# Position products of two attention pairs stacked on 128 rows

### What is the reference?

```python
q, k, v = qkv(groupnorm(x))                       # 12 heads of 16, 1024 positions
attn = einsum('bqc,bkc->bqk', q * 16 ** -0.5, k)
rel_h = einsum('bhwc,hkc->bhwk', r_q, Rh)         # Rh[h, k] = rel_pos_h[h - k + 31]
rel_w = einsum('bhwc,wkc->bhwk', r_q, Rw)
attn = softmax(attn + rel_h[:, :, :, :, None] + rel_w[:, :, :, None, :])
x = x + (attn @ v) @ proj_w + proj_b
```

### What was edited?

Two pairs ("a couple") are stacked in 64 rows, so that `q_parts` holds q high of two pairs over q low of two pairs, 128 rows. The tables get two planes: the high parts on all rows, the low parts on the upper 64. A line takes two products of 96 columns, one for each plane, where one of 192 columns took two lines' worth of rows before. GpSimd no longer repeats q nor centres x (VectorE does that). q is split in three pieces and not six. All value products stand behind the position products, the folding products ahead of them. Transfers take whole 4 KB lines, the first pair's h goes in two DMAs and not eight, and `place_w(1, 1)` no longer waits for pair 0's rows. The fillers that keep TensorE busy work on an idle tile of 128x128, in other numbers, the first of them without waiting for a load; four more stand ahead of the first scores. The adapters of layer 2 are made in pair 2 and not pair 1.

```diff
-LINES = BLOCK
-REL_UNITS = 2 * SIDE // (2 * LINES)
+LINES = 4
+REL_UNITS = 2 * SIDE // LINES
-CLOCK = ((7, 1, 3), (2, 1, 3))
+READY = 4
+CLOCK = ((22, 2, 4, READY), (5, 2, 4, READY))
+FILL = 128
-REL_BANKS = (0, 1, 2, 3, 6, 7)
+REL_BANKS = (0, 1, 6, 7, 2, 3)
-        self.q_parts = sb("q_parts", [QROWS, PAIRS, N], F32R)
+        self.q_parts = sb("q_parts", [128, COUPLES, N], F32R)
-        self.tables = sb("tables", [QROWS, 1 + 2 * TABLE], F32R)
+        self.tables = sb("tables", [128, 2, 2 * TABLE], F32R)
@@ place_first_h
-    for b in range(2):
-        for g in range(COLBLOCKS):
-            eng.dma_start(rows[:, :, bass.ts(2 * g + b, GRID // 2)], t.h_parts[part][b::2, 0, bass.ts(g, GRID // 2)].bitcast(F32)
-                          ).then_inc(S.h_first, 16)
+    rows = t.h_parts[part][0::2, 0, :]
+    eng.dma_start(t.q[0][MAIN + KROWS * part:MAIN + KROWS * (part + 1)].bitcast(F32), rows.bitcast(F32)).then_inc(S.h_first, 16)
@@ sync_layer
     place_w(0, 0)
-    sp.wait_ge(S.rows[0], 16 * rows_loads(0))
     place_w(1, 1)
-def centre_first(nc, pool, t, S):
-def repeat_q(nc, pool, t, S):
@@ tensor_layer
-            nc.tensor.matmul(t.banks[0][0:CH, 0:2 * CH], t.averages[:, 0, :], t.averages[:].rearrange("p a c -> p (a c)"),
-                             start=True, stop=True)
+            nc.tensor.matmul(t.banks[0][:, 0:FILL], t.idle[:], t.idle[:], start=True, stop=True)
-    value_unit(0)
-    value_unit(1)
+    if "fold" in hooks:
+        hooks["fold"]()
-        for i in range(LINES):
-            for b in range(2):
+        for j in range(2):
+            for i in range(BLOCK):
...
-                last = nc.tensor.matmul(dst, table_window(t, is_w, line, b), queries,
-                                        start=(i == 0 and b == 0), stop=(i == LINES - 1 and b == 1), skip_group_check=True)
+                for part in range(2):
+                    last = nc.tensor.matmul(dst, table_window(t, part, is_w, line), queries, start=(part == 0), stop=(part == 1),
+                                            skip_group_check=True)
-    value_unit(2)
-    value_unit(3)
-    if "fold" in hooks:
-        pe.wait_ge(S.v_taken, V_UNITS)
-        hooks["fold"]()
+    pe.wait_ge(W.wv_set, 2)
+    for u in range(V_UNITS):
+        value_unit(u)
+    pe.wait_ge(S.v_taken, 1)
+    keep_clock(clock[3])
@@ vector_layer
+    nc.vector.tensor_scalar(t.centred[:, 0, :], t.x[:, 0, :], t.means[:, 0:1], None, ALU.subtract).then_inc(S.centred0, 1)
```

More of the change, by code:

```diff
@@ L43 @@
 QPART = 2 * HD
-PARTS = 3
-QROWS = PARTS * QPART
+COUPLE = 2 * QPART
 W_HI = 2 * HD
@@ L59 @@
 V_UNITS = KTILES // 2
-LINES = BLOCK
-REL_UNITS = 2 * SIDE // (2 * LINES)
+LINES = 4
+REL_UNITS = 2 * SIDE // LINES
 TABLE_UNITS = REL_UNITS // 2
-LINE = PAIRS * SIDE
+LINE = PAIRS // 2 * SIDE
 HSPAN = SPAN - (VARIANTS - 1) * KROWS
@@ L75 @@
 INVERSE_HIGH = 1e20
-Q_SPLITS = PAIRS
+COUPLES = PAIRS // 2
+Q_SPLITS = COUPLES
 K_SPLITS = 2
 QK_SPLITS = Q_SPLITS + K_SPLITS
-CLOCK = ((7, 1, 3), (2, 1, 3))
+READY = 4
+CLOCK = ((22, 2, 4, READY), (5, 2, 4, READY))
+FILL = 128
 UNITS = [(n, oc) for n in range(NHALF) for oc in range(NC2)]
@@ L87, in rows_loads @@
 def rows_loads(p):
-    return 4 * (p // 2 + 1)
+    return 5 * (p // 2 + 1)
 def keys_loads(p):
-    return PARTS * (p // 2 + 1)
+    return 3 * (p // 2 + 1)
 def h_loads(p):
-    return 2 * ((p + 1) // 2)
+    return (p + 1) // 2
+H_FIRST = 16 * 2
 def output_rows(p, n):
@@ L128, in v_bank @@
 def v_bank(t, u):
-    return t.acc[u % 2][:, 0:2 * C]
+    return t.banks[REL_BANKS[u]][:, 0:2 * C]
 class WeightSemaphores:
@@ L227, in __init__ @@
         self.gaps_set = sem("gaps_set")
+        self.idle_set = sem("idle_set")
         self.folded = sem("folded")
@@ L258, in __init__ @@
         self.lora_b = sb("lora_b", [2 * (N // 128), 3, C])
-        self.table_rows = sb("table_rows", [QROWS, TABLE])
+        self.table_rows = sb("table_rows", [128, TABLE])
         self.averages = sb("averages", [CH, 2, CH])
         self.ident = sb("ident", [128, 128])
-        self.tables = sb("tables", [QROWS, 1 + 2 * TABLE], F32R)
+        self.tables = sb("tables", [128, 2, 2 * TABLE], F32R)
         self.eps = sb("eps", [CH, 1])
+        self.idle = sb("idle", [128, FILL])
         self.warm = sb("warm", [CH, 1])
@@ L297, in __init__ @@
         self.x_hi, self.x_lo = (self.q[0][0:CH, VARIANTS - NC2 + part] for part in range(2))
-        self.h_parts = [self.q[1][:, 1:VARIANTS].rearrange("p v e n -> p (v e n)")[:, GRID * PAIRS * part:GRID * PAIRS * (part + 1)]
-                        .rearrange("p (u n) -> p u n", u=PAIRS) for part in range(2)]
+        self.h_parts = [self.q[1][:, 1:VARIANTS].rearrange("p v e n -> p (v e) n")[:, COUPLES * part:COUPLES * (part + 1)] for part in range(2)]
         self.w_hi, self.w_lo = (self.split[0:CH, 2 * NC2 + part, 0:NC2 * 2 * C].rearrange("p (k n) -> p k n", k=NC2)
                                 for part in range(2))
[L302 to L305, removed]
+        self.w_parts = [self.split[:, COUPLES * part:COUPLES * (part + 1), :] for part in range(2)]
+        self.k_hi = [self.late[COUPLE:128, 0], self.late[:, 1]]
+        self.k_lo = [self.late[0:COUPLE, 0], self.late[:, 2]]
         self.onehot = self.divided[:, 0:KROWS * SIDE]
@@ L341, in lora_products @@
     for c in range(NC2):
-        last = nc.tensor.matmul(t.acc[0][0:CH, C * c:C * (c + 1)], t.lora_a[:, j, CH * c:CH * (c + 1)], t.lora_b[0:4, j, :],
+        last = nc.tensor.matmul(t.acc[1][0:CH, C * c:C * (c + 1)], t.lora_a[:, j, CH * c:CH * (c + 1)], t.lora_b[0:4, j, :],
                                 start=True, stop=True)
@@ L353, in add_adapters @@
             dst = t.w[:, c, C * j:C * (j + 1)]
-            nc.vector.scalar_tensor_tensor(dst, t.acc[0][0:CH, C * c:C * (c + 1)], LORA_SCALE, dst, ALU.mult, ALU.add
+            nc.vector.scalar_tensor_tensor(dst, t.acc[1][0:CH, C * c:C * (c + 1)], LORA_SCALE, dst, ALU.mult, ALU.add
                                            ).then_inc(W.lora_added, 1)
@@ L389, in split_value_weights, with own_table @@
     eng.wait_ge(W.wv_set, 2)
+def own_table(t, part, g):
+    return t.tables[QPART * g:QPART * (g + 1), part].rearrange("p (n a) -> p n a", a=2)[:, :, g % 2]
 def round_tables(eng, t, W, G):
@@ L395, in round_tables @@
     eng.wait_ge(G.gaps_set, 1)
-    eng.tensor_copy(own_tables(t), t.table_rows[:]).then_inc(W.table_hi, 1)
+    for g in range(128 // QPART):
+        eng.tensor_copy(own_table(t, 0, g), t.table_rows[QPART * g:QPART * (g + 1), :]).then_inc(W.table_hi, 1)
 def split_tables(eng, t, W):
[L401 to L404, removed]
@@ L407, in own_tables @@
[L407 to L416, removed]
-def place_first_h(eng, t, S, part):
-    rows = t.q[0][MAIN + KROWS * part:MAIN + KROWS * (part + 1)].rearrange("p v e n -> p (v e) n").bitcast(F32)
-    for b in range(2):
-        for g in range(COLBLOCKS):
-            eng.dma_start(rows[:, :, bass.ts(2 * g + b, GRID // 2)], t.h_parts[part][b::2, 0, bass.ts(g, GRID // 2)].bitcast(F32)
-                          ).then_inc(S.h_first, 16)
+    eng.wait_ge(W.table_hi, 128 // QPART)
@@ new lines, in split_tables, with table_window @@
+    for g in range(2):
+        eng.tensor_tensor(own_table(t, 1, g), t.table_rows[QPART * g:QPART * (g + 1), :], own_table(t, 0, g).bitcast(F32), ALU.subtract
+                          ).then_inc(W.table_set, 1)
+    eng.wait_ge(W.table_set, 2)
+def table_window(t, part, is_w, line):
+    first = 2 * ((TABLE_H if is_w else 0) + (SIDE - 1 - line) * (2 if is_w else 2 * VARIANTS))
+    return t.tables[:, part, first:first + 128]
+def place_first_h(eng, t, S, part):
+    rows = t.h_parts[part][0::2, 0, :]
+    eng.dma_start(t.q[0][MAIN + KROWS * part:MAIN + KROWS * (part + 1)].bitcast(F32), rows.bitcast(F32)).then_inc(S.h_first, 16)
@@ L431, in sync_layer @@
 def sync_layer(nc, sp, t, S, G, scratch, exact):
     def place_q(p, i):
-        sp.dma_start(t.q[i][0:W_HI, 0].bitcast(F32), t.q_parts[0:2 * QPART, p, :].bitcast(F32)).then_inc(S.rows[i], 16)
-        sp.dma_start(t.q[i][Q_LAST:MAIN, 0].bitcast(F32), t.q_parts[2 * QPART:QROWS, p, :].bitcast(F32)).then_inc(S.rows[i], 16)
+        c, own = divmod(p, 2)
+        high, low = (t.q_parts[first + QPART * own:first + QPART * (own + 1), c, :].bitcast(F32) for first in (0, COUPLE))
+        for first, rows in ((0, high), (HD, high), (Q_LAST, low)):
+            sp.dma_start(t.q[i][first:first + HD, 0].bitcast(F32), rows).then_inc(S.rows[i], 16)
@@ L444, in place_h @@
         for v in range(VARIANTS):
-            for part in range(2):
-                source = scratch["h"][part, :, p - 1].rearrange("(r v e) n -> v r e n", v=VARIANTS, e=2)[v]
-                sp.dma_start(t.q[i][MAIN + KROWS * part:MAIN + KROWS * (part + 1), v].bitcast(F32), source).then_inc(S.h_rows[i][v], 16)
+            source = scratch["h"][:, p - 1].rearrange("(k v e) n -> v k e n", v=VARIANTS, e=2)[v]
+            sp.dma_start(t.q[i][MAIN:128, v].bitcast(F32), source).then_inc(S.h_rows[i][v], 16)
```

(155 more changed lines are left out.)

9 lines of the change are left out of this document (removed).

### What did one profiled run look like?

One profiled execution on the slowest core, in us unless ns is written; L12 is line 12 of the kernel. 1 busy time (PEld: TensorE's weight loads), 2 busy tenths in 40 slices (PEclk: granted clock), 3 DMA queues, 4 the chain that ended last, 5 costly groups with the idle time before them and its releaser, 6 DMA issues.

```text
span 332.4 us, 4169 instructions; the slowest of 8 cores (327.8 to 332.4 us)
## 1 busy us (share of the span) xinstructions
PE 306.9 (92%) x1563; PEld 160.9 (48%) x1563; DVE 158.3 (48%) x257; ACT 236.0 (71%) x273; POOL 46.4 (14%) x48
## 2 busy tenths in 40 slices
PE   5799999999999999999979899599999999999990
PEld 4578985433433333333237898333333333333320
DVE  2888634413393436460685964441716161814060
ACT  1357534799699999999345754489999999999910
POOL 6935103040130000000032410300000000000000
PEclk9998555999999999999987855599999999999997
DMA  7316886588393959500000678656869696930011
GB/s 169 80 23 109 209 118 118 162 166 123 69 127 65 145 74 141 80 2 0 0 1 7 105 175 169 96 188 92 114 99 117 98 119 100 124 53 2 0 47 55
DMA packets 14265, 31.08 MB, mean 93 GB/s; under 512 B 3320, under 2 KB 5176, under 8 KB 14240
## 3 DMA queue, kind: packets, MB, share of 16 engines
q1 hardware_dynamic: 12416, 24.68, 48.5%
q0 software_dynamic: 1712, 6.01, 5.5%
q10 hardware_dynamic: 112, 0.07, 0.1%
HBM read 7.94 MB, written 6.03 MB: 42 GB/s over the span
## 4 chain that ended last, share of the span: by engine, by line
PE 83%; DMA 4%; ACT 4%; DVE 3%; SPq 1%; issue 1%; POOL 1%; ACTq 0%
PE scores L612 33%; PE acc L623 29%; PE scores L600 5%; PE scores L558 5%; PE scores L639 4%; DMA q<-split 2%; PE acc L568 2%; PE acc L600 2%; ACT q_parts L739 2%; DMA x<-in_x 2%; ACT probs_ring L777 1%; PE scores L722 1%; PE acc L1019 1%; DVE q L858 1%; DVE probs_ring L854 1%
## 5 line engine op out<-in xcount | busy, mean ns | idle before, releaser
L777 ACT ACTIVATE probs_ring<-scores 128x1024 f32<-128x1024 f32 x192 | 185.9, 1022 | 31.7 <-PE scores L612 31.7
L612 PE MATMUL scores<-q,k 128*128 128x512 f32 x384 | 117.6, 430 | 5.2 <-DMA q<-split 4.4
L612 PEld LDWEIGHTS scores<-q,k 128*128 128x128 f32 x384 | 67.0, 194 | 93.1 <-issue 40.1
L623 PE MATMUL acc<-probs_ring,v 128*32 128x512 f32 x768 | 103.5, 611 | 1.3 <-ACT probs_ring L777 1.3
L896 DVE CAST q<-q 112x2048 fp32r<-112x2048 f32 x36 | 43.9, 1274 | 36.7 <-DMA q<-split 13.5
L901 DVE STREAM_TRANSPOSE turned<-acc 128x512 f32<-128x512 f32 x12 | 8.6, 716 | 88.2 <-PE acc L623 88.2
L623 PEld LDWEIGHTS acc<-probs_ring,v 128*32 128x32 f32 x768 | 15.2, 108 | 37.5 <-issue 32.0
L558 PE MATMUL scores<-q,split 96*128 96x512 f32 x72 | 22.1, 476 | 2.5 <-DVE q L858 1.3
L600 PE MATMUL scores<-q_parts,tables 96*128 96x192 f32 x96 | 21.0, 391 | 1.3 <-issue 0.9
L600 PEld LDWEIGHTS scores<-q_parts,tables 96*128 96x128 f32 x96 | 20.3, 312 | 1.6 <-issue 1.0
L558 PEld LDWEIGHTS scores<-q,split 96*128 96x128 f32 x72 | 17.0, 239 | 7.8 <-issue 1.8
(11 more groups left out here) (83 smaller groups left out, 177.8 us busy)
## 6 DMA issues: line engine op xcount, KB each, us to landing
q<-split SPq DMA_DIRECT2D x24, 256.0 KB, 5.7
scratch_h<-q POOLq DMA_DIRECT2D x8, 640.0 KB, 6.7
q<-scratch_h SPq DMA_DIRECT2D x80, 64.0 KB
k<-late SPq DMA_DIRECT2D x36, 128.0 KB, 7.8
q<-q_parts SPq DMA_DIRECT2D x12, 256.0 KB, 7.0
q<-q_parts SPq DMA_DIRECT2D x12, 128.0 KB, 7.4
q<-q SPq DMA_DIRECT2D x16, 64.0 KB
x<-in_x SPq DMA_DIRECT2D x4, 192.0 KB, 4.9
```

Source lines behind the costliest of these rows:

```text
L612: last = nc.tensor.matmul(dst[:, half(n)], t.k[p % 2][:, e, bass.ts(KEY_TILES[s], 128)], t.q[p % 2][:, KEY_TILES[s] % VARIANTS, e, half(n) ...
L623: last = nc.tensor.matmul(t.acc[p % 2][VW * m:VW * (m + 1), :], t.v[:, p, KEY_TILES[s], HD * e:HD * e + VW], probs[:, e, half(n)], start=( ...
L777: nc.scalar.activation(t.probs[n % P_RING][:, e, :], score_buffer(t, m)[:], ACT.Exp, bias=-SHIFT).then_inc(S.exp_done, 1)
```

### What were the times without the change?

| | |
|---|---|
| time, median of 3 runs | 334.72 us (334.69 to 336.0) |
| the profiled execution: its time, its span on the slowest core | 334.3 us, 332.4 us |
| spans of the eight cores | 327.8 to 332.4 us |
| mean granted clock of the cores | 0.892 to 0.916 |
| TensorE matmuls busy | 306.9 us (92%) |
| TensorE weight loads busy | 160.9 us (48%) |
| ScalarE, VectorE, GpSimd busy | 236.0, 158.3, 46.4 us |
| DMA | 14265 packets, 31.08 MB |

### What did the forecast say?

TensorE at 1.2 GHz was taken as the limit ahead of each layer's first scores. Savings of 7 plus about 2 us (layer 2) and 4.5 plus 2 (layer 1), less 1.5 for fillers, gave -14, 321; taken 323 us, range 314 to 338.

### Did it help?

Change in run time: +6.2%.

The changed kernel takes 356.29 us (median of 5 runs) against 334.72 us, a ratio of 1.062 (95% interval 1.060 to 1.065): 21.6 us slower. The ratio leaves out one of the five runs, at 393.36 us, in which one die had a lower clock than the other. The profiled execution spans 354.1 us (before: 332.4), with a mean granted clock of 0.867 on its slowest core.

A forecast was written before the change was run, and what follows sets the result against it.

The forecast's parts named there:

- the case that the clock fell: Position products of both layers: clock falls again although all rows are filled, every value product behind the fall; 343 us.
- The step that failed: Position products at half clock: 128 products at an estimated 0.13 us each take 17 us.
- The sum for half clock: Ahead of first scores: products 17 us, values 10.6, fillers 3; layer 1 loses 6 us, layer 2 about 2.
- The likeliest case: Position products of both layers: filling all 128 rows holds full clock; sum -14 us, 321, taken as 323 us.
- the 0.71 us assumed: Position products at full clock: two units start 0.71 us apart, so 16 units take about 11.5 us.
- Value products behind the fall: Ahead of first scores: if the clock falls, all 48 value products run at half clock, 10.6 us.
- the worse case: The half-clock alternative for the position products and what follows them, 343 us.
- The transfer hides behind the values: Layer 2, ahead of first scores: the 8.07 us transfer of the last w rows hides behind the value products.
- 2 us earlier and not 7: Layer 2 at full clock: first scores start near 204.5 us, 7 us earlier than 211.47 us.
- The opening fillers, charged with 1.5 us: Start of the kernel: the longer opening fillers may cost 1.5 us.

### Why was the prediction wrong?

The prediction was 323 us with 314 to 338 as its range, and 343 us in the case that the clock fell. Measured were 356.29 us.

**The main cause.** Each of the 64 lines of a layer took one position product of 192 columns before and takes two of 96 after, so the change doubles the loads of 128 weight columns and leaves the streamed columns as they were. At 1.2 GHz such a product takes 0.213 us whether it streams 96 columns or 192: the stage went from 13.2 to 25.0 us in layer 1 and from 13.6 to 24.7 us in layer 2, 23 us in all, against 21.6 us lost. Cutting the old kernel's products in two, with nothing else changed, took 356.55 us against 335.23; taking the second product of each line out of the changed kernel gave 336.22 us.

**The step that failed.** For half clock the prediction put "128 products at an estimated 0.13 us". It named the added weight loads, but gave a product of half the columns little more than half the price of one of 192. Measured were 0.213 us: 27.3 us for 128 at half clock where 17 was put, 10 us too little in each layer. That is more than the 13 us between 343 and 356.29 us, since the first 24 to 35 products of each layer still ran at full clock, at 0.11 us each. The rows before had a sign of it: 16 products of 192 columns took 3.61 us, with weight loads busy 10.00 of 10 us beside them, so that the loads could be what set the pace. Blocks of such products by themselves, put ahead of the scores, settled it: at half clock 0.21 us a product with 48, 96 and 192 streamed columns, and 0.11 us with 64 weight columns. The Trainium skill, "TensorE: Matmul & The Clock Gate", section "LDWEIGHTS (loading the stationary operand)", says that a weight load lasts by its columns and not by the rows it fills. The traces agree, with 0.213 us on 96 and on 128 rows. The Trainium skill's formula there, columns / 1.2 in ns, gives an estimate of 107 ns for 128 columns; that fits the 0.11 us seen at full clock, not the 0.213 us at half, where the measurement decides. The sum for half clock had a slip besides: 17, 10.6 and 3 us from 185 us end at 215.6 us in layer 2, 4 us behind the 211.47 us of before, where a loss of 2 was put.

**The likeliest case held the clock.** The 323 us rested on a clock that stays at 2.4 GHz with all rows filled. On the profiled core it fell about 2.6 us into the position products of layer 1 and at about 202 us in layer 2, on the other cores at 29.5 to 34.5 us and at 200.2 to 203.0 us, and it stayed down up to the scores. The idea behind it was half right. With two lines merged into one product of 192 columns, the clock rose during the position products where these filled 128 rows and stayed at 1.2 GHz where they filled 96. With 96 columns for each load, as in the change, 128 rows did not hold it. Even at full clock a unit of eight products took 0.89 us (evictions began at 199.24 and 200.13 us), not the 0.71 us assumed, again 0.11 us for each load: 14.2 us for 16 units where 11.5 was put.

**Value products behind the fall.** That all value products would run at half clock was named for the worse case, and its size was right: both halves take 5.3 us, where the first half took 2.8 us before. The four fillers ahead of the scores took 1.76 us, less than the 3 us put down.

**The transfer hides behind the values.** The transfer of the last w rows, 8.07 us in the chain before, is out of the chain of the changed kernel, as forecast, but only because TensorE was so late. Where two lines' products were merged into one of 192 columns on 128 rows, the values came back to full clock (2.84 us for 24), the transfer of the w rows took 11.4 and 12.4 us and the kernel 338.2 us. Layer 2's first scores came there 41.4 us after its first norm statistics, against 43.4 us before: 2 us earlier and not 7, although the clock was back at 2.4 GHz for the last of the position products and for the values. That the stores of h and the loads of k beside it stretch the transfer is argued from a DMA share of 0.88 to 1.11 in that stretch (44 to 56 us), and wasn't tested.

**The front.** Layer 1's position products start 2.8 us later. Two things show in the trace. The low parts of x take VectorE 4.78 us against 3.03 us before, while GpSimd now works on the tables; in layer 2, where GpSimd rests then, they take 2.74 us as before. And the clock was at 0.50 from 12 to 28 us, where it was 1.00 before: 26 q and k products took 9.81 us, where 25 of them in layer 2, at full clock, took 6.11 us. That GpSimd's work is the reason for the first is argued, not tested; eight more opening fillers held the clock up to about 17 us only and left the time at 356.5 us, so what a clock held through these products would bring stays open. Layer 2 reaches its position products 6.1 us sooner, more than the 3 us put down: besides the value products (2.65 us), which moved behind, VectorE's first two passes over x take 0.74 and 0.81 us instead of 1.55 and 1.63, now that GpSimd centres nothing beside them (the reason is argued here too), and the clock is 1.00 throughout, where it was 0.50 for the first q and k products before (0.64 on average from 174 to 180 us). The opening fillers, charged with 1.5 us, ended at 7.68 us, ahead of the moments at 9.90 us, and cost nothing.

### What carries over to other kernels?

Count weight loads, not only streamed columns: where weight loads are busy for the whole of a stage, splitting products costs in full, and only fewer weight columns or more streamed columns for each load help (0.213 us a product with 48, 96 or 192 streamed columns at half clock, 0.11 us with 64 weight columns). A saving from a higher clock needs its own check of what ends last next; here a transfer of 11 to 12 us stood right behind. Before pricing a product by its columns, look whether weight loads are busy all through a run of them; where they are, the interval in that run may be the load's, and halving the columns may not shorten it.

### What did the runs show of the hardware?

- The granted clock differed with the rows filled: in layer 1, position products of 192 columns and the values behind them ran at 0.50 from 36 to 48 us on 96 rows, and went from 0.50 to 1.00 at about 40 us on 128 rows, with the same number of weight loads and streamed columns; TensorE was busy for 3.92 to 4.00 of every 4 us in both. The higher clock brought no time: 338.2 us on 128 rows, 335.4 us on 96.
- At 1.2 GHz the pace of float32r products with 128 weight columns is 0.213 us from 48 to 192 streamed columns; at 2.4 GHz it is 0.11 us with 96. With 192 columns gathered in pairs of neighbours it is not halved at full clock: in the kernel before, a unit of four took 0.71 us, 0.18 us each, and sixteen by themselves at full clock took 0.17 us each (280.68 to 283.28 us), against 2.82 / 24 = 0.12 us for the value products, whose 192 columns lie side by side.
- Float32 fillers of 128x128 at full clock took 0.15 us an instruction (44 in 6.62 us), where those of 192 columns on 96 rows took 0.34 us (14 in 4.79 us); each filler is two instructions.
